# A gather kernel: VectorE's compare for a later half step, ahead of the eight adds or behind the first two

### What does this kernel compute?

```python
xn = _layernorm(x)                                   # (6250, 256)
support = xn @ weight
msgs = edge_val[:, None] * support[edge_col]         # 200000 edges
agg = segment_sum(msgs, edge_row, num_segments=6250) # edge_row=src, edge_col=dst
gnn = relu(agg + bias + xn)
x = x + gnn + _L0_mix_ref(xn)                        # attention, layer norms, relu feed-forward
x = x + _L0_ffn_ref(_layernorm(x))                   # 8 experts, 2 chosen for each row
```

### Which lines change?

`select(s + 3)` (`AHEAD_LOW` is 3) moves from ahead of `carry_on(s)` into it, behind the two adds of the first pair (`q == 0`). The instructions are the same; on VectorE the compare now stands behind the wait for TensorE's first pair.

```diff
             def carry_on(s):
                 ...
                 for q in range(UNITS):
                     for t in range(2):
                         g = s * HALF + q * 2 + t
                         there = R[:, ds(where[q * 2 + t], 1), :].rearrange("p a d -> p (a d)")
                         if g:
                             dve.wait_ge(carried, g)
                         if t == 0:
                             dve.wait_ge(summed, s * HALF + (q + 1) * 2)
                         dve.tensor_tensor(out=there, in0=there, in1=ps[q][:, t * D:(t + 1) * D], op=ALU.add).then_inc(carried, 1)
+                    if q == 0 and s + AHEAD_LOW < STEPS_G:
+                        select(s + AHEAD_LOW)
...
             select(2)
             for s in range(STEPS_G):
-                if s + AHEAD_LOW < STEPS_G:
-                    select(s + AHEAD_LOW)
                 if local(FULL, s) == 16:
                     finish(FULL, 1)
                 carry_on(s)
```

### What did one profiled run look like?

The page is one execution under the profiler, slowest core; times in us unless marked ns, Lnnn a source line. Parts: engine busy times, 40 slices in busy tenths (PEclk is TensorE's granted clock), DMA queues, the critical chain, the costliest instruction groups (busy, mean ns, idle before and its releaser), DMA issues.

```text
span 3284.9 us, 44422 instructions
## 1 busy us (share of the span) xinstructions
PE 2354.6 (72%) x11552; PEld 1754.1 (53%) x11552; DVE 1883.4 (57%) x4497; ACT 1306.1 (40%) x2935; POOL 2018.5 (61%) x1991
## 2 busy tenths in 40 slices
PE   5787466666766685767867677685867755699998
PEld 4565344444444453545545454454545534588887
DVE  8999444444454656556474655656556455655532
ACT  4554134334433343433334333343433332355543
POOL 1666666656666666666665666666656664456653
PEclk8888588788778898988888888887878867699999
DMA  4221534333443343333443333344333334565553
GB/s 132 87 58 37 127 96 109 102 94 100 101 106 87 90 111 104 90 99 98 105 107 88 105 93 103 100 102 104 94 94 92 99 101 142 172 145 130 116 106 52
DMA packets 405134, 334.82 MB, mean 102 GB/s; under 512 B 252065, under 2 KB 347935, under 8 KB 404767
## 3 DMA queue, kind: packets, MB, share of 16 engines
q0 software_dynamic: 101312, 238.01, 26.7%
q10 hardware_dynamic: 233431, 41.78, 7.1%
q1 hardware_dynamic: 70152, 52.20, 5.7%
HBM read 273.05 MB, written 53.17 MB: 99 GB/s over the span
## 4 chain that ended last, share of the span: by engine, by line
PE 38%; DVE 18%; issue 14%; another core or an unknown queue 11%; ACT 4%; DVEq 2%; POOL 1%; DMA 1%; ACTq 0%; POOLq 0%; SPq 0%
PE ps L1094 11%; DVE R L1913 8%; PE ps L1162 5%; PE ps L1170 5%; PE ps L1288 5%; PE ps L1276 5%; ACT hot L1448 3%; PE ps L1113 1%; PE ps L1130 1%; DVEq L1913 1%; DVE is_low L1898 1%; DVE xnT L1973 1%; PE ps L931 1%; DVE stats L1846 1%
## 5 line engine op out<-in xcount | busy, mean ns | idle before, releaser
L847 POOL DMA_INDIRECT rows<-support,t_dst x1576 | 1529.2, 970 | 857.0 <-issue 433.6
L1913 DVE TENSOR_TENSOR R<-R,ps 128x256 f32 x1624 | 682.6, 420 | 981.0 <-PE ps L1094 386.1
L1094 PE MATMUL ps<-rows,hot 128*128 x3248 | 947.1, 450 | 406.3 <-DVE R L1913 296.4
L1094 PEld LDWEIGHTS ps<-rows,hot 128*128 128x128 f32 x3248 | 718.4, 228 | 625.7 <-issue 509.8
L1448 ACT ACTIVATE hot<-is_low,t_w 128x128 f32<-128x128 bf16 x1624 | 691.7, 513 | 324.4 <-remote 124.8
L825 POOL DMA_INDIRECT slots<-rec,st_pos x160 | 202.5, 1266 | 159.4 <-ACT rec L1361 77.5
L889 POOL DMA_INDIRECT out<-y_w,zt x105 | 167.4, 1594 | 159.2 <-DMA out<-y_w,zt 70.5
L1162 PE MATMUL ps<-xnT,w_sb 128*128 128x512 f32 (+1 forms) x416 | 199.6, 632 | 77.3 <-ACT uT L1524 40.1
L1288 PE MATMUL ps<-w_all,h_t 128*128 x840 | 195.3, 385 | 3.5 <-DVE y_w L2297 2.7
L1276 PE MATMUL ps<-zt_t,w_sel 128*128 128x256 f32 (+1 forms) x912 | 194.4, 367 | 3.3 <-issue 2.6
L1162 PEld LDWEIGHTS ps<-xnT,w_sb 128*128 128x128 f32 x416 | 85.1, 214 | 179.4 <-issue 106.3
(11 more groups left out here) (321 smaller groups left out, 2835.2 us busy)
## 6 DMA issues: line engine op xcount, KB each, us to landing
rows<-support,t_dst POOLq DMA_INDIRECT x1576
zt<-routed SPq DMA_DIRECT2D x48, 268.0 KB
xa<-in_x ACTq DMA_DIRECT2D x23, 512.0 KB
xin<-in_x SPq DMA_DIRECT2D x16, 384.0 KB
support<-sup_sb ACTq DMA_DIRECT2D x16, 384.0 KB
xf<-in_x ACTq DMA_DIRECT2D x12, 512.0 KB
resid<-fin ACTq DMA_DIRECT2D x12, 512.0 KB
out<-work SPq DMA_DIRECT2D x12, 512.0 KB
```

Source lines behind the costliest of these rows:

```text
L847: pool.indirect_dma_start(out=rows[:, (w + 1) % RINGW, :], out_offset=None, in_=support, in_offset=bass.IndirectOffsetOnAxis(ap=t_dst[:, w ...
L1094: last = pe.matmul(ps[q][:, t * D:(t + 1) * D], lhsT=hot[o][:, q * 2 + t, :], rhs=rows[:, ds(slot[q * 2 + t], 1), :].rearrange("p a d -> p ...
L1913: dve.tensor_tensor(out=there, in0=there, in1=ps[q][:, t * D:(t + 1) * D], op=ALU.add).then_inc(carried, 1)
```

### How long did it take before?

| what | value |
|---|---|
| time, median of 3 runs | 2898.22 us |
| span of the profiled execution | 3284.9 us |
| VectorE busy | 1883.4 us (57%) |
| TensorE busy | 2354.6 us (72%) |
| ScalarE busy | 1306.1 us (40%) |
| GpSimd busy | 2018.5 us (61%) |
| TensorE's granted clock from 417 to 900, 900 to 1300 and 1300 to 2781 us | 0.82, 0.83, 0.83 |
| chain that ended last, shares of the span | TensorE 38%, VectorE 18%, "issue" 14%, "another core or an unknown queue" 11%, ScalarE 4% |
| the compare's line in this chain | 1% |

### Did it help?

The edit hardly moved the run time (+0.34%).

The kernel after takes 2909.11 us (median of 8 runs, 2904.87 to 2914.49) against 2898.47 us before (8 runs): ratio 1.0034, 95% interval 1.0024 to 1.0045, or +10.6 us. That is clear of noise, and within the 0.5% that was called "no change".

What follows compares the result with a forecast made beforehand. It took the kernel as bound by TensorE, VectorE and ScalarE handing work round, none full. 27 us lost and 19 us won summed to +8 us, called no change; it forecast 2904 us, 8 in 10 between 2874 and 2938 us.

Steps and rivals of the forecast that it cites:

- none is full: Between about 417 and 2781 us: TensorE, VectorE and ScalarE hand work round over 203 half steps, none of them full.
- The adds of pairs two to four come 0.68 us later: Where VectorE comes early: compare moves behind its wait, delaying later adds; a fifth of half steps, 40 x 0.68 = 27 us lost.
- 19 us won where TensorE stands before the first pair: Where VectorE comes late: first pair freed 0.68 us sooner; a third of 83 waits, 28 x 0.68 = 19 us won.
- +8 us: Whole kernel: sum of 27 us lost and 19 us won, within the noise, so no change.
- The strongest rival: Compare in the serial chain of half of all half steps: 68 us, 2966 us; slower by over 0.5% given 0.32.

### Why the forecast of the time held and its reasons did not

The forecast was 2904 us, no change; the kernel took 2909.11 us, 10.6 us more than before. The main cause: GpSimd issues the gather's 1576 indirect DMAs back to back, 946 ns each with about 305 ns between, and that sets the length of the gather. A DMA that starts while a compare is running is lengthened by what is left of the compare, less about 127 ns. Ahead of the adds 68 DMAs met a compare so, behind the first pair's adds 104, and the time that this added grew from 13.1 to 25.7 us. Other instructions with two inputs in SBUF shifted along and added, in the net, most of the remaining 3 us. The gather stretch grew by 15.2 us in the two profiles, one of each kernel, the time by 10.6 us in the medians. With the compare left out and a reciprocal of 0.77 us, which has one input, in its two places, the kernels took 2884.85 and 2889.40 us against 2900.09 us of the kernel before beside them: without the compare's contention both are faster than before, and the two places differ by 4.6 us.

Point by point:

- TensorE, VectorE and ScalarE hand the gather's work round and "none is full": this is the step that failed, as it leaves GpSimd out. GpSimd is full: in both kernels no gather DMA but the first waits more than 0.3 us. The page of before said 61% busy, with 417 us of waits for freed windows, but that page belongs to an execution of 3284.9 us, 387 us longer than the timed 2898 us. Most of those waits could not fit into the timed run: 1576 DMAs at 970 + 305 ns are 2009 us, and the gather of that page was about 2380 us long; less 387 us that leaves about 1990.
- The adds of pairs two to four come 0.68 us later and cost an estimated 27 us in a serial chain. Not so: GpSimd's idle time before its DMAs is 484.3 us with the compare in either place, and what follows the last gathered window is 509.6 and 509.7 us. With the reciprocal in the compare's place behind the first pair the adds were as late and the kernel was still 10.7 us faster than before.
- 19 us won where TensorE stands before the first pair, because its bank comes free sooner. That wait was read as 296 us; in a profile near the timed length it is 107 us before and 97 us after. So it did shrink, by 11 us, but a lead of TensorE could not shorten a stretch that GpSimd sets.
- The sum of the 27 us lost and the 19 us won, +8 us, came near +10.6 us by chance: neither reached the time, and their remainder had the right size. (Added to 2898 us it gives 2906, not the 2904 us forecast.) The contention was in no term.
- The strongest rival, a compare in the serial chain of half of all half steps at 68 us, did not come about either. The later place is slower, by another mechanism.

The Trainium skill bears on the cause: "SBUF — State Buffer", section "Who interferes with whom", says that a VectorE instruction with two SBUF inputs contends with a GpSimd instruction that reads SBUF. The gather's DMA takes its row numbers from `t_dst` in SBUF, and the traces agree: in the kernel after the compare (both inputs in SBUF) lengthened the DMAs that started in it by 247 ns in the mean, and the adds into R (one input in PSUM) by nothing at the 456 starts where more than 140 ns of the add were left, 290 ns in the mean. `tensor_tensor` of one shape, 128x512 in fp32, does both: with two SBUF inputs it added 339 ns at 12 starts with 465 ns left, with one input in PSUM nothing at 31 starts with 408 ns left.

Why the old place was caught less often is not settled. Of 203 compares 66 started later than 0.7 us behind a DMA's start before, and 96 after; by the durations above (0.68 us, a DMA every 1.25 us, 127 ns without effect) only those lengthen the next DMA. If the compares fell evenly over the period of 1.25 us, the estimate is 25 us (55% caught, 0.23 us each, 203 times), so it is the new place that is ordinary and the old one that was good. No run varied the place further.

### What carries over to other kernels?

Compare the span of the profile with the timed runs first: where it is 13% longer, subtract before believing a wait, and ask whether an engine that seems to idle would fill the shorter time. Where GpSimd issues DMAs back to back and sets the time, as here, ask of a VectorE instruction with two SBUF inputs how often a DMA starts in it and how much of it is then left, even if VectorE has slack. Moving such an instruction redraws those meetings for everything behind it as well; here a reorder that looked free cost 0.3%.

### What did the runs show of the hardware that was not expected?

- An indirect DMA of GpSimd that starts within a VectorE instruction with two SBUF inputs is lengthened by what is left of it, less about 127 ns: 1024-element adds of two SBUF tiles had 674 ns left in the mean and added 547 ns (12 starts, the kernel after). The rule gives 26.8 us for the compares of the kernel after (measured for the same ones, with more than 127 ns left, 25.6) and 13.0 us for the kernel before (measured 13.0).
- The other way round it cost little. In the kernel after, two compares that began 14 and 17 ns ahead of a DMA took 735 and 739 ns in place of the median of 684, and these two DMAs were not lengthened (942 and 946 ns). No other compare there took over 693 ns, wherever it started.
- The same compare as a scalar_tensor_tensor takes 1.22 us in place of 0.68 us and holds the DMAs too (71.5 us over 206 starts, behind the first pair). Short ones of 256 elements with a per-partition scalar do the same: with 359, 341 and 188 ns left they added 232, 215 and 62 ns in the kernel after. At most other starts the running one had under 127 ns left, and the DMA was not lengthened although the next one followed at once.
- Two inputs in SBUF are not the only way. A tensor_scalar from SBUF to SBUF (32x1624, int32) has one, and with 675 ns left it added 547 ns after and 544 ns before, one start each; the reciprocals, also with one, added nothing. What tells the two apart was not tried.
